# Edge tables on GpSimd, two-way scans in the edge attention, fewer bias products

### What does this kernel compute?

```
x = x + gnn0(ln(x), adj);  x = x + ffn0(ln(x))     # attention; 8 experts, 512 hidden, relu, top 2
x = x + gnn1(ln(x), adj);  x = x + ffn1(ln(x))     # two convolutions, then LSTMs over windows of 1, 2, 3, 4;
                                                   # ffn1: 8 experts, 128 hidden, gelu, and out = tokens + sum
x = x + gnn2(ln(x), adj, src, dst); x = x + ffn2(ln(x))  # edge attention; 16 experts, 256 hidden, relu, layernorm(tokens + sum)
x = x + gnn3(ln(x), adj);  x = x + ffn3(ln(x))     # hops; 8 experts, 256 hidden, gelu
# gnn2, 256 edges, 4 heads:
e = einsum(leaky_relu(Xq[:, src] + Xq[:, dst]), a) + log(adj[src, dst] + 1e-8)
ex = exp(e - segment_max(e, src)[src]);  attn = ex / segment_sum(ex, src)[src]
out = segment_sum(attn * Xv[:, dst], src) @ W_out.T
# every expert: y = act(x @ w1 + b1) @ w2 + b2, scaled by its routing weight and summed
```

### Which lines change?

- Edge tables: the ends arrive by two DMAs, one that puts them into columns (one number for each partition), one that repeats them in all 128 partitions. 19 GpSimd operations, each waiting for the one before, make keys, permutation, `at_src`, `at_dst` and the scan masks; VectorE keeps the ranks, ScalarE copies the sorted ends. The keys' 14 matmuls, four transposes and the `last_t` table go.
- `Edges`: scores are made turned (16 rows x 256 edges), 4 matmuls of 256 columns instead of 16 of 4. A forward and a backward scan give each edge its segment's maximum, and again its sum. The way by nodes goes (`of_node`, `of_edge`, `sum_node`, `sum_edge`), and the stage has 20 steps instead of 28.
- Output biases b2: high and low rows in one tile, one product instead of two. In layer 1 the sum with the tokens is made by GpSimd ahead, not by two identity products. LSTM biases: as the bias operand of Tanh where one activation serves one gate, by products of fewer columns elsewhere.
- `Up` and `Down`: the product with the low half comes last, and only it waits for that half.
- Warm products and the order of turns are new (65 products before, 75 after).

```diff
# OutputBiases, Mixture routing
+        self.rows = chip.sb(f"b2_{layer.n}", [P, P], F32R)     # high rows, and low rows at LOW = 32
+    def pool(self, pool, t):
+        if t == 1 and self.added:
+            x = self.chip.group(self.norm.g)
+            pool.tensor_tensor(x, x, self.side.xn[:, :], ALU.add).then_inc(self.added, 1)
# Up
-        pe.matmul(bank, w.high[:, mix.first(k)], low_x, start=False, stop=False)
-        pe.matmul(bank, w.low[:, mix.first(k)], high_x, start=False, stop=True).then_inc(mix.up_ready, 1)
+        pe.matmul(bank, w.low[:, mix.first(k)], high_x, start=False, stop=False)
+        if k == 0:
+            mix.routing.wait_tokens_low(pe)
+        pe.matmul(bank, w.high[:, mix.first(k)], low_x, start=False, stop=True).then_inc(mix.up_ready, 1)
# Down
-            for half in (mix.biases.high, mix.biases.low):
-                pe.matmul(bank, half[:, :], chip.own_weights[mix.g][:, :], start=(half is mix.biases.high), stop=False)
-            if mix.layer.residual != "plain":
+            pe.matmul(bank, mix.biases.rows[:, :], chip.own_weights[mix.g][:, :], start=True, stop=False)
+            if mix.layer.residual == "layernorm":
...
+        pe.wait_ge(mix.high_ready, mix.units + k + 1)
+        pe.matmul(bank, w.high[:, mix.second(k)], high, start=False, stop=False)
+        pe.matmul(bank, w.low[:, mix.second(k)], high, start=False, stop=False)
         mix.wait_low(pe, k)
+        pe.matmul(bank, w.high[:, mix.second(k)], low, start=False, stop=(k == mix.K - 1)).then_inc(mix.down_ready, 1)
# Lstm
+    def bias_by_pe(self, j, first):
+        return self.p > 1 and (j in (self.O, self.F) if first else j in (self.G, self.I))
     def high_products(self, pe, gates, first, last):
         for j in gates:
+            biased = self.bias_by_pe(j, first)
+            if biased:
+                column = self.column(j)
+                pe.matmul(self.bank(j, first, last), self.chip.lstm_bias_rows[:, :],
+                          self.chip.lstm_selector[:, column:column + 1].to_broadcast([P, (last - first) * self.width]),
+                          start=True, stop=False, skip_group_check=True)
...
-                    act.activation(self.value(first), self.bank(first), ACT.Tanh).then_inc(self.taken, 1)
+                    act.activation(self.value(first), self.bank(first), ACT.Tanh, bias=self.bias(first)).then_inc(self.taken, 1)
# EdgeTables
+    def pool(self, pool, t):
+        if t == 0:
+            pool.wait_ge(self.loaded, 32)
+            make(pool.tensor_copy(self.column, self.ends_column))
+            make(pool.tensor_copy(self.column_r[:, :], self.column))
+            make(pool.tensor_copy(self.src_row, self.ends_row[:, 0:EDGES]))
+        if t == 1:
+            for e in range(ET):
+                make(pool.tensor_scalar(self.key_col[:, e:e + 1], self.column[:, e:e + 1], float(EDGES), own, ALU.mult, ALU.add))
+            make(pool.tensor_scalar(self.key_col[:, 1:ET], self.key_col[:, 1:ET], float(P), None, ALU.add))
+            make(pool.tensor_scalar(self.src_row, self.src_row, float(EDGES), None, ALU.mult))
+            make(pool.tensor_tensor(self.key_all, self.src_row, numbers, ALU.add))
+        if t == 4:
+            pool.wait_ge(self.step, self.RANKED)
+            for e in range(ET):
+                make(pool.tensor_scalar(self.perm[:, e, :], numbers, self.rank[:, e:e + 1], None, ALU.is_equal))
+        if t == 7:
+            self.sorted.wait_taken(pool)
+            make(pool.tensor_scalar(self.at_src, self.sorted_ends[:, 0, :], own, None, ALU.is_equal))
+            make(pool.tensor_scalar(self.at_dst, self.sorted_ends[:, 1, :], own, None, ALU.is_equal))
+        if t == 8:
+            for end, value in ((0, 0.0), (EDGES, FAR)):
+                make(pool.memset(self.barred[:, end:end + 1], value))
+                make(pool.memset(self.kept[:, end:end + 1], 0.0))
+            make(pool.tensor_tensor(self.change, self.sorted_ends[:, 0, 0:EDGES - 1], self.sorted_ends[:, 0, 1:EDGES],
+                                    ALU.subtract))
+        if t == 9:
+            make(pool.tensor_scalar(self.barred[:, 1:EDGES], self.change, 0.0, FAR, ALU.is_lt, ALU.mult))
+            make(pool.tensor_scalar(self.kept[:, 1:EDGES], self.change, 0.0, None, ALU.is_ge))
# Edges
+                mm = pe.matmul(self.scored.psum[0:ROWS, 0:EDGES], table.heads[:, b * ROWS:(b + 1) * ROWS],
+                               self.leaky[b // 2][:, at:at + EDGES], start=(b == 0), stop=(b == GB - 1))
...
+            dve.tensor_tensor_scan(self.running, barred[:, 0:EDGES], self.rows, FAR, ALU.add, ALU.max).then_inc(self.step, 1)
+        if t == 9:
+            self.wait_step(dve, self.RUN)
+            dve.tensor_tensor_scan(self.whole[:, ::-1], barred[:, EDGES:0:-1], self.running[:, ::-1], FAR, ALU.add, ALU.max)\
+                .then_inc(self.step, 1)
+            self.wait_step(dve, self.PEAKED)
+            dve.tensor_tensor(self.shifted, self.rows, self.whole, ALU.subtract).then_inc(self.step, 1)
+        if t == 11:
+            dve.wait_ge(self.exp_ready, self.n + 1)
+            dve.tensor_tensor_scan(self.running, kept[:, 0:EDGES], self.shifted, 0.0, ALU.mult, ALU.add).then_inc(self.step, 1)
+            self.wait_step(dve, self.SUM)
+            dve.tensor_tensor_scan(self.whole[:, ::-1], kept[:, EDGES:0:-1], self.running[:, ::-1], 0.0, ALU.mult, ALU.max)\
+                .then_inc(self.step, 1)
# order
-PRODUCTS = (23, 3, 7, 4, 9, 5, 8, 6)
+PRODUCTS = (21, 5, 7, 4, 15, 11, 8, 4)
# loads, between the first constants and the others
-                sp.dma_start(tables.ends, ins["ends"]).then_inc(tables.loaded, 16)
+                sp.dma_start(tables.ends_column, ins["ends"].rearrange("o (n p) -> p (o n)", p=P),
+                             allow_slow_non_contiguous=True).then_inc(tables.loaded, 16)
+                sp.dma_start(tables.ends_row, ins["ends"].to_broadcast([P, 2 * EDGES])).then_inc(tables.loaded, 16)
```

More of the change, by code:

```diff
@@ L345 @@
     ticks = 3
+    LOW = 32
     def __init__(self, chip, layer):
@@ L353, in __init__ @@
         self.same = slice(first, first + MOST)
-        self.high, self.low = (chip.sb(f"b2_{layer.n}_{half}", [P, P], F32R) for half in ("high", "low"))
+        self.rows = chip.sb(f"b2_{layer.n}", [P, P], F32R)
         layer.biases = self
-        layer.b2_ready = self.before + 5
+        layer.b2_ready = self.before + 4
     def pool(self, pool, t):
@@ L362, in pool @@
                 pool.wait_ge(self.step, self.before)
-            for rows in (self.high, self.low):
-                pool.tensor_scalar(rows[:, :], self.chip.const("ident"), 0.0, None, ALU.mult).then_inc(self.step, 1)
+            pool.tensor_scalar(self.rows[:, :], self.chip.const("ident"), 0.0, None, ALU.mult).then_inc(self.step, 1)
     def dve(self, dve, t):
@@ L368, in dve @@
             dve.wait_ge(self.chip.layer_one.others_loaded, 16)
-            dve.wait_ge(self.step, self.before + 2)
+            dve.wait_ge(self.step, self.before + 1)
             for first in (0, HALF):
-                dve.tensor_copy(self.high[first:first + MOST, :], self.raw).then_inc(self.step, 1)
+                dve.tensor_copy(self.rows[first:first + MOST, :], self.raw).then_inc(self.step, 1)
         if t == 2:
-            dve.wait_ge(self.step, self.before + 4)
-            dve.tensor_tensor(self.low[0:MOST, :], self.raw, self.high[self.same, :].bitcast(F32), ALU.subtract)\
+            dve.wait_ge(self.step, self.before + 3)
+            dve.tensor_tensor(self.rows[self.LOW:self.LOW + MOST, :], self.raw, self.rows[self.same, :].bitcast(F32), ALU.subtract)\
                 .then_inc(self.step, 1)
@@ L710, in __init__ @@
         E = layer.E
+        self.added = side.sem("tokens_added") if layer.residual == "normed" else None
         self.full = layer.weighting == "probs"
@@ L836, in weigh @@
             dve.wait_ge(self.step, spread)
-            twice = side.weights_twice[:, :].rearrange("p (b n e) -> p b n e", b=GB, n=2)[:, :, :, 0:E]
-            first, second = (hot[:, :, i, :].unsqueeze(2).to_broadcast([P, GB, 2, E]) for i in range(2))
-            then(dve.tensor_tensor(twice, first, second, ALU.add))
+            thrice = side.weights_thrice[:, :].rearrange("p (b n e) -> p b n e", b=GB, n=4)[:, :, 0:3, 0:E]
+            first, second = (hot[:, :, i, :].unsqueeze(2).to_broadcast([P, GB, 3, E]) for i in range(2))
+            then(dve.tensor_tensor(thrice, first, second, ALU.add))
 class Mixture:
@@ L1409, in weight, with column, bias @@
         return (self.split.w.high, self.split.w.low, self.split.w.raw)[half][:, at:at + P]
[L1411 to L1417, removed]
+    def column(self, j):
+        return (self.p - 1) * 4 + self.COLUMN[j]
+    def bias(self, j):
+        return self.chip.layer_one.bias[:, self.column(j):self.column(j) + 1]
+    def bias_by_pe(self, j, first):
+        return self.p > 1 and (j in (self.O, self.F) if first else j in (self.G, self.I))
```

(126 more changed lines are left out.)

249 lines of the change are left out of this document (86 added, 163 removed).

### Where does the old version spend its time?

How to read it: one execution, slowest core, us unless ns; L and a number is a source line. 1 busy time by engine, 2 the same in 40 slices (tenths; PEclk the granted TensorE clock), 3 DMA queues, 4 the chain that set the end, 5 groups by cost and what they waited for, 6 DMA issues and landing times.

```text
span 451.0 us, 8542 instructions; the slowest of 8 cores (447.3 to 451.0 us)
## 1 busy us (share of the span) xinstructions
PE 413.1 (92%) x2014; PEld 330.0 (73%) x2014; DVE 339.2 (75%) x882; ACT 313.1 (69%) x631; POOL 189.1 (42%) x171
## 2 busy tenths in 40 slices
PE   2868999999999986899799899999999999899997
PEld 1756778887888775778578577788878877578885
DVE  3787998998867757666756547888888887788764
ACT  2257887887577575787486366658867565599884
POOL 3043557455322322112425212556546667343563
PEclk9996999999999999999999989999999999899999
DMA  7950310021100391000200003335363310030501
GB/s 216 334 188 4 112 44 11 1 95 43 31 1 1 102 309 57 1 1 2 94 2 0 1 1 97 70 56 156 31 157 75 70 49 0 3 94 4 164 25 47
DMA packets 11121, 31.01 MB, mean 69 GB/s; under 512 B 1281, under 2 KB 1921, under 8 KB 9410
## 3 DMA queue, kind: packets, MB, share of 16 engines
q1 hardware_dynamic: 11074, 30.47, 24.3%
HBM read 29.81 MB, written 0.66 MB: 68 GB/s over the span
## 4 chain that ended last, share of the span: by engine, by line
PE 74%; DVE 10%; issue 5%; ACT 4%; DMA 4%; POOL 1%; DVEq 1%; ACTq 0%; SPq 0%; POOLq 0%
PE group_psum L948 9%; PE group_psum L1175 8%; PE group_psum L1177 8%; PE group_psum L1176 8%; PE group_psum L949 8%; PE group_psum L950 8%; PE group_psum L1422 2%; DMA small_high<-group_rows 1%; PE group_psum L1428 1%; DMA small_raw<-group_rows 1%; PE group_psum L735 1%; PE group_psum L2003 1%; PE group_psum L2010 1%; PE group_psum L570 1%; PE group_psum L1415 1%
## 5 line engine op out<-in xcount | busy, mean ns | idle before, releaser
L1132 POOL TENSOR_TENSOR group_hid_low<-group_work,group_hid_high 128x512 fp32r<-128x512 f32 x88 | 123.2, 1403 | 155.5 <-ACT group_hid_high L1115 155.3
L1115 ACT ACTIVATE group_hid_high<-group_work 128x512 fp32r<-128x512 f32 x176 | 107.2, 626 | 23.4 <-DVE group_work L1102 17.4
L1065 ACT ACTIVATE group_psum<-group_psum,constants 128x512 f32<-128x512 f32 x80 | 52.2, 655 | 30.4 <-PE group_psum L950 29.9
L948 PE MATMUL group_psum<-tokens_high,big_high 128*128 128x512 f32 x128 | 53.8, 421 | 2.9 <-DVE group_work L1099 2.0
L1175 PE MATMUL group_psum<-group_hid_high,big_high 128*128 128x512 f32 x128 | 52.0, 406 | 0.0
L949 PE MATMUL group_psum<-tokens_low,big_high 128*128 128x512 f32 x128 | 50.9, 398 | 0.0
L950 PE MATMUL group_psum<-tokens_high,big_low 128*128 128x512 f32 x128 | 50.9, 398 | 0.0
L1177 PE MATMUL group_psum<-group_hid_high,big_low 128*128 128x512 f32 x128 | 50.7, 396 | 0.0
L1176 PE MATMUL group_psum<-group_hid_low,big_high 128*128 128x512 f32 x128 | 50.5, 394 | 0.0
L1130 DVE SCALAR_TENSOR_TENSOR group_hid_low<-group_work,group_hid_high 128x512 fp32r<-128x512 f32 x56 | 46.1, 827 | 1.3 <-ACT group_hid_high L1115 1.3
L549 POOL TENSOR_TENSOR group_rstd<-group_var_eps,norm_minus_half 128x4 f32<-128x4 f32 x16 | 17.0, 1063 | 57.4 <-DVE group_minus_mean L526 57.4
(11 more groups left out here) (291 smaller groups left out, 957.9 us busy)
## 6 DMA issues: line engine op xcount, KB each, us to landing
big_raw<-in_experts SPq DMA_DIRECT2D x8, 1024.0 KB, 12.8
small_raw<-group_rows SPq DMA_DIRECT2D x27, 256.0 KB, 5.2
small_high<-group_rows SPq DMA_DIRECT2D x27, 256.0 KB, 4.3
mid_raw<-in_lstm SPq DMA_DIRECT2D x2, 1024.0 KB, 22.2
mid_raw<-in_experts SPq DMA_DIRECT2D x2, 1024.0 KB, 7.1
small_raw<-in_experts SPq DMA_DIRECT2D x1, 1024.0 KB, 4.9
constants<-in_constants SPq DMA_DIRECT2D x1, 972.5 KB, 8.2
x_all<-in_x SPq DMA_DIRECT2D x2, 256.0 KB, 5.8
```

What stands on the lines that cost most here:

```text
L948: pe.matmul(bank, w.high[:, mix.first(k)], high_x, start=True, stop=False)
L1065: act.activation(mix.raw_hidden(k), mix.product(k), mix.layer.act, bias=mix.bias(k)).then_inc(mix.hid_ready, 1)
L1115: act.activation(mix.halves(k)[0], mix.hidden(k), ACT.Relu if mix.rectified[k] else ACT.Copy).then_inc(mix.high_ready, 1)
L1132: return engine.tensor_tensor(low, mix.hidden(k), high.bitcast(F32), ALU.subtract)
```

### How fast was the old version?

| | us |
|---|---|
| median of 3 runs | 452.52 (452.25 to 453.06) |
| profiled execution, its own time | 452.57 |
| its span, slowest core (all cores 447.3 to 451.0) | 451.0 |
| TensorE (PE) busy | 413.1 (92%) |
| VectorE (DVE) busy | 339.2 (75%) |
| ScalarE (ACT) busy | 313.1 (69%) |
| GpSimd (POOL) busy | 189.1 (42%) |
| chain that ended last: PE, DVE, issue, ACT, DMA | 74%, 10%, 5%, 4%, 4% |

### What was expected?

TensorE was taken to bound the kernel, busy 413.1 of 451.0 us. From 452.5 us, about 10 for matmuls and 4 at the start came off, 1 to 2 were lost: 440.0 us, between 432 and 449.

### Faster or slower?

The edit saved 0.61% of the run time.

The changed kernel takes 450.45 us (median of 8 runs; before 452.98 us in 8 runs beside it), a ratio of 0.9939 with an interval of 0.9923 to 0.9954. In one of the eight runs of each kernel the cores of one die ran at a lower granted clock (474.85 and 476.38 us), and the ratios use the others. The change saves 2.5 us by the medians and 2.8 us by the ratio, where 12.5 us were forecast.

The account below looks back on a forecast made before the run.

Parts of the forecast that it names:

- matmuls taken out shorten the end nearly one for one: Whole kernel: TensorE's removed matmul time comes off the end nearly fully, if the new order leaves no new gaps.
- the start: Tables and first attention: without key products and a 1.48 us VectorE multiplication, the first expert comes 3 to 5 us sooner.
- the edge stage: Score products and about ten small products fewer on TensorE: some 3.5 us gained for two groups.
- the new order: Turns of the whole kernel: matmul savings hold if the order leaves no new gaps; no size of its own.
- 1 to 2 of losses: Whole kernel: 1 to 2 us lost to the warm products and to chains that don't shrink with TensorE.
- The LSTM's bias products: LSTM: 30 bias products, 8.3 us busy, become 24 of at most 384 columns, giving 3 to 4 us back.
- The 12 products for b2 and the tokens: Output biases and layer 1's tokens: 8 and 4 products of 512 columns dropped, 0.23 us each, 2.8 us gained.
- Ten more warm products: Added TensorE products: could cost 2.3 us, but should lie mostly in gaps.
- The term of 0.7 us for each group: Edge stage: 16 score products of 1.68 us become 4 at 0.235 each, which gives back 0.7 us.
- the 8 assumed: Start: VectorE lighter by about 8 us, part of the reason for an earlier first expert.
- The rival of late tables: Start: GpSimd's chain ends tables 15 us later, first Down stalls TensorE, about 455 us; slower given 0.05.

### Why was the prediction wrong?

It foresaw the direction, and missed the size by nearly five times: 12.5 us forecast, 2.5 to 2.8 us measured.

- **The step that failed: "matmuls taken out shorten the end nearly one for one".** It was read from a share of 92% busy and from expert stretches where TensorE hardly waits. Counted as TensorE's busy time times its granted clock, 9.9 us of matmuls left the kernel. Of these, 3.7 came back as TensorE's idle time, 2.4 as slow clock and about 2 as a wider distance of the slowest core from the mean one. This is the main cause of the measured outcome.
- **Where it failed: the start, the edge stage and the new order, not the bias parts.** The forecast for the bias parts was about 6.3 us (2.8 for b2 and the tokens, 3 to 4 for the LSTM). With the bias and token products put back into the changed kernel it took 456.25 us instead of 450.45, so seen from there the bias parts are worth 5.8 to 6.2 us. The rest, where some 6 us of gain were forecast (3.5 in the edge stage, 4 at the start, less 1 to 2 of losses), is 3.4 us slower than before. About 0.6 of these are the mean core's and 2.7 the wider distance of the slowest core.
- **The LSTM's bias products, 3 to 4 us forecast.** Whether they are worth that depends on the order. In the old one they had filled waits for ScalarE: with all of the change's bias parts and nothing else the kernel took 457.55 us against 452.98, TensorE's wait for the LSTM's inputs grew from 1.3 to 4.8 us on core 0, and the time lost to the clock from 5 to 9 us. Products that nobody reads, added there, won back 1.5 to 2.7 us.
- **The 12 products for b2 and the tokens, 2.8 us forecast.** The change gives the tokens' sum to GpSimd, 1.26 us each; the forecast had no term for it. With this part alone in the old order the kernel was 0.4% slower. The addition stood ahead of a norm's `rstd` there; in the new order it stands behind.
- **The new order, taken as a risk and not as a term.** Each half alone is slower than the kernel before, by 1.1% (bias parts, old order) and 0.75% (the rest, new order), and both together are 0.6% faster. Which turn of the order does it, beyond the place of GpSimd's addition, is not known.
- **Ten more warm products, "mostly in gaps".** That held, and was undervalued: with twelve of them left out the kernel was 0.5% slower and its clock 0.58 in the stretch behind.
- **The edge stage, 3.5 us forecast.** The score products were counted as 0.235 us each, but the trace has two rows for each f32 product, so one takes 0.46: four take 1.83 us, where eight narrow ones took 1.68. The term of 0.7 us for each group was a cost of 0.15. The way by nodes did go, but the time from layer 1's first expert product to layer 2's first, with the edge stage in it, rose from 76.1 to 78.0 us in the mean core.
- **The start, 3 to 5 us forecast.** The median core starts its experts 3.0 us sooner (37.0 → 34.0) and ends layer 0 2.8 us sooner (156.2 → 153.4), the low end of the forecast; but the slowest core of the profile starts only 0.7 us sooner, and the slowest core sets the time. The ends land 1 to 5 us later than in the kernel before, where the first table operation ran at 7.87 us, and GpSimd's chain ends just ahead of a norm that waits for it. VectorE got lighter by 4.4 us in the first 34 us (21.8 → 17.4), not by the 8 assumed.
- **The rival of late tables.** The tables' last step ends at 38.1 to 42.3 us, where it ended at 35.8 to 36.7: later, but not by the 15 us at which the first `Down` was to stall. No `Down` stalled. What the late ends and the chain on GpSimd did was to delay a norm and to spread the cores' starts over 4.0 us, where it was 0.7.

What stays open: the 3.4 us by which tables, edge stage and order without the bias parts are slower than before were not taken apart by runs, and the spread of the cores, which is most of them, was not removed by any run: with the ends laid out by columns and the scan masks made later, the kernel took 452.51 us. Nor was it tried whether another order would give the rest of the 9.9 us back.

### What carries over to other kernels?

Price a removed matmul by what ends TensorE's next wait: where the engine waits for ScalarE or a norm anyway it can be worth nothing, and can cost time through the clock. The same parts were worth their full length in an order made for them. When a change comes with a new order, each part has to be judged in both orders, as here two parts that each made the kernel slower made it faster together. And look at all cores: a mean core 4.8 us faster gave 3 us at the slowest.

### What was not expected of the hardware?

- Useless products can pay: about 4.2 us of them in the LSTM stretch won back 1.5 to 2.7 us (the intervals overlap a little), and twelve warm ones in the edge stretch (2.8 us at 0.233 us each) won 2.2 us.
- The clock can fall on one core of eight that run the same program: on the slowest core it stood at 0.73 and 0.76 between 220 and 240 us, at 1.00 on core 6, with nearly the same waits before it. That core took 4.0 us more for the stretch.
- The DMA that puts 512 numbers into 128 partitions, with the 256 KB broadcast behind it, landed between 9.1 and 12.7 us on cores that run the same program. The Trainium skill, "DMA: Bandwidth & Descriptors", section "Rules for kernel authors", says that a non-contiguous last dimension lowers to one descriptor per element; with contiguous pieces of 16 bytes the landing was still 9.3 to 11.4 us, so no run here shows that this was the cause.
